# Edge stages of a graph network: attribute loads issued by ScalarE, a later place for tanh and GELU, ReLU on VectorE

**Profiler page.** One profiled execution on the slowest core, in us unless ns is written; L12 is line 12 of the kernel. 1 busy time (PEld: TensorE's weight loads), 2 busy tenths in 40 slices (PEclk: granted clock), 3 DMA queues, 4 the chain that ended last, 5 costly groups with the idle time before them and its releaser, 6 DMA issues. The chain is left out here.

```text
span 7441.9 us, 136661 instructions
## 1 busy us (share of the span) xinstructions
PE 5561.1 (75%) x29812; PEld 3816.2 (51%) x29813; DVE 4375.6 (59%) x15078; ACT 1760.2 (24%) x3492; POOL 3264.1 (44%) x3354
## 2 busy tenths in 40 slices
PE   3511788869666666666666499999999998699999
PEld 3411344447533343333343266666666666587877
DVE  7887777761278888888887544444444443422222
ACT  0000688840122222222222222222222221100000
POOL 0100400000177777777777177777777775000000
PEclk9975778779888888888887677777777776899999
DMA  1060232236444444444445122222222223476666
GB/s 36 4 232 10 101 103 101 100 117 264 147 90 92 91 91 91 92 91 91 91 91 87 23 47 47 47 47 47 47 47 47 47 47 32 155 264 232 259 238 228
DMA packets 1052582, 764.67 MB, mean 103 GB/s; under 512 B 868977, under 2 KB 978241, under 8 KB 1032914
## 3 DMA queue, kind: packets, MB, share of 16 engines
q1 hardware_dynamic: 896866, 509.55, 23.8%
q0 software_dynamic: 131808, 243.11, 13.9%
q10 hardware_dynamic: 23776, 10.58, 0.5%
HBM read 657.77 MB, written 143.22 MB: 108 GB/s over the span
## 5 line engine op out<-in xcount | busy, mean ns | idle before, releaser
L1794 POOL DMA_INDIRECT rows<-node_rows_wide,idx_ring x1612 | 1552.9, 963 | 511.7 <-issue 490.1
L1794 POOL DMA_INDIRECT rows<-node_rows,idx_ring x1612 | 1524.7, 946 | 492.6 <-issue 491.1
L1843 PE MATMUL ps_sum<-hots,act_ring 128*97 128x128 f32 x3224 | 576.6, 335 | 776.8 <-DVE hots L1828 727.4
L1843 PEld LDWEIGHTS ps_sum<-hots,act_ring 128*97 128x97 f32 x3224 | 468.9, 202 | 1079.9 <-DVE accT L1837 1055.8
L1370 PE MATMUL ps_conv<-conv_rows,adj_ring 128*128 128x288 bf16 x7497 | 942.5, 288 | 47.8 <-DMA adj_ring<-adjacency 25.0
L1837 DVE TENSOR_TENSOR accT<-accT,ps_sum 97x128 f32 (+1 forms) x3224 | 910.7, 282 | 5.2 <-PE ps_sum L1843 4.0
L1370 PEld LDWEIGHTS ps_conv<-conv_rows,adj_ring 128*128 128x128 f16 x7497 | 738.6, 99 | 236.6 <-issue 25.8
L1870 PE MATMUL ps_e<-w1e,aT 128*128 128x384 f32 x1612 | 792.9, 627 | 21.9 <-DVE aT L1905 21.9
L1140 PE MATMUL ps_blocks<-end_hot 128*128 128x256 bf16 x2800 | 674.2, 409 | 112.9 <-DVE end_hot L1120 104.5
L1120 DVE TENSOR_TENSOR end_hot<-iota_h,lanes 128x1536 bf16<-128x1536 bf16 x700 | 631.0, 964 | 157.0 <-ACT ps_blocks L1168 89.1
L1950 PEld LDWEIGHTS ps_w<-w2w,hid 97*128 97x128 f32 x3224 | 480.9, 229 | 471.3 <-issue 382.4
(11 more groups left out here) (331 smaller groups left out, 6206.8 us busy)
## 6 DMA issues: line engine op xcount, KB each, us to landing
adj_ring<-adjacency SPq DMA_DIRECT2D x144, 2176.0 KB, 7.8
adjacency<-panels SPq DMA_DIRECT2D x588, 128.0 KB, 1.7
idx_ring<-sorted_pairs SPq DMA_DIRECT2D x1612, 1.0 KB
attr_ring<-sorted_attr SPq DMA_DIRECT2D x1612, 16.0 KB
rows<-node_rows_wide,idx_ring POOLq DMA_INDIRECT x1612
attr_ring<-sorted_attr SPq DMA_DIRECT2D x1612, 8.5 KB
rows<-node_rows,idx_ring POOLq DMA_INDIRECT x1612
sorted_attr<-in_edge_attr SPq DMA_DIRECT2D x5, 5000.0 KB
```

The costliest lines, as they stand in the source:

```text
L1794: g.indirect_dma_start(out=rows[:, r, j, 0:width], out_offset=None, in_=table, in_offset=bass.IndirectOffsetOnAxis(ap=idx, axis=0)).then_i ...
L1843: last = pe.matmul(ps_sum[0:M, r % 2, j, :], what(r, j), hots[:, r % 2, j, :], start=True, stop=True)
```

**Old kernel.**

| what | value |
|---|---|
| time, median of 3 | 7439.56 us (7436.9 to 7450.12) |
| profiled execution, own time | 7443.64 us |
| its span | 7441.9 us |
| granted TensorE clock, mean | 0.812 |
| busy: PE / DVE / ACT / POOL | 75% / 59% / 24% / 44% |
| gated stage, 3000 to 3700 us: PE, DVE, ACT, POOL busy | 437.49, 574.81, 169.51, 531.44 us |
| filter stage, 4500 to 5000 us: PE, DVE, ACT, POOL busy | 465.68, 229.43, 118.45, 378.11 us |
| granted clock in these two stretches | 0.82, 0.75 |
| filter stage, matmul of the first layer (`ps_e`, L1943) | 774 ns, two for each group |
| filter stage, matmul of the second layer (`ps_w`, L1950) | 325 ns mean of 3224, eight for each group |
| filter stage, matmul of the sums (`ps_sum`, L1843) | 352 ns mean of 3224, eight for each group |
| filter stage, VectorE's one-hot (L1831) and addition (L1837) | 295 and 283 ns, four of each for each group |

**Computes.**

```python
# layer 1, gated: 32 attributes per edge
edge_input = concatenate([x[src], edge_attr], axis=-1)
messages = gelu(edge_input @ mW1 + mb1) @ mW2 + mb2
gates = sigmoid(gelu(edge_input @ gW1 + gb1) @ gW2 + gb2)
aggregated = segment_sum(messages * gates, dst, num_segments=N)

# layer 2, filter: 17 attributes per edge
h = relu(edge_attr @ W1.T + b1)
w = h @ W2.T + b2
agg = segment_sum(w * x[src], dst, num_segments=N)
```

**Modification.** In both stages the loop over the four attribute loads moves from SyncE's queue to ScalarE's, as the last step of a turn, and SyncE keeps the index loads. In the gated stage tanh and GELU take lags of 5 and 4 in ScalarE's list instead of 3 and 2, the copy of the indices 4 instead of 0, and tanh no longer waits for an earlier gate. In the filter stage the copy of the turned attributes takes a lag of 4 instead of 0, and ReLU becomes a `max` with 0 on VectorE, as the last step of its turn.

```diff
+                def rows_of(q, engine):
+                    return nc.values_load_multi_w_load_instructions(
+                        tile_row[0:1, dyn(q * G, G)], [engine], min_val=0, max_val=PADDED,
+                        skip_runtime_bounds_check_because="clamped to the last tile's row")[1]
+
+                def attributes(eng, engine, q, r):
+                    for j, row in enumerate(rows_of(q, engine)):
+                        if kind == "gated":
+                            to = attr_ring[j * EA:(j + 1) * EA, r, :, :]
+                            of = attr_a_h[dyn(row, P), :].rearrange("(c i) f -> i c f", i=EA)
+                        else:
+                            to, of = attr_ring[:, r, j, 0:EB], attr_b_h[dyn(row, P), :]
+                        eng.dma_start(to, of).then_inc(attr_ready[r].sem, 16)
+
+                def load_attributes(a, q, turn, r):
+                    past(a, rows_used, q - (GPI - 1))
+                    attributes(a, ACTE, q, r)
...
                     def load(q, turn, r):
                         past(sp, rows_used, q - (GPI - 1))
...
-                        for j, row in enumerate(rows_of(q)):
-                            if kind == "gated":
-                                to = attr_ring[j * EA:(j + 1) * EA, r, :, :]
-                                of = attr_a_h[dyn(row, P), :].rearrange("(c i) f -> i c f", i=EA)
-                            else:
-                                to, of = attr_ring[:, r, j, 0:EB], attr_b_h[dyn(row, P), :]
-                            sp.dma_start(to, of).then_inc(attr_ready[r].sem, 16)
...
                         def tanh(q, turn, r):
                             past(a, logits, q + 1)
-                            past(a, gate1, q - 2)
...
-                        turns(a, [(tanh, 3), (gelu, 2), (keep, 0)])
+                        a.wait_ge(copied.sem, 16 * COPIES)
+                        turns(a, [(tanh, 5), (gelu, 4), (keep, 4),
+                                  (lambda q, t, r: load_attributes(a, q, t, r), 0)])
...
                     @block.scalar
                     def _(a):
-                        def relu(q, turn, r):
-                            past(a, edge_mm, q + 1)
-                            past(a, edge_mm2, q - 1)
-                            a.activation(hid[0:D, r % 2, :], ps_e[0:D, r % 2, :], ACT.Relu).then_inc(edge_act.sem, 1)
-                        turns(a, [(lambda q, t, r: keep_attrT(a, q, t, r, KB, edge_mm), 0), (relu, 1)])
+                        turns(a, [(lambda q, t, r: keep_attrT(a, q, t, r, KB, edge_mm), 4),
+                                  (lambda q, t, r: load_attributes(a, q, t, r), 0)])

                     @block.vector
                     def _(v):
+                        def relu(q, turn, r):
+                            past(v, edge_mm, q + 1)
+                            past(v, edge_mm2, q - 1)
+                            v.tensor_scalar(hid[0:D, r % 2, :], ps_e[0:D, r % 2, :], 0.0, None,
+                                            ALU.max).then_inc(edge_act.sem, 1)
...
-                        turns(v, [(lambda new, old: hots_and_adds(v, new, old), 4, 5), (times, 3)])
+                        turns(v, [(lambda new, old: hots_and_adds(v, new, old), 4, 5), (times, 3), (relu, 1)])
```

More of the change, by code:

```diff
@@ L1748, in _ @@
                 def _(sp):
[L1749 to L1755, removed]
                     def load(q, turn, r):
@@ L1762, in load @@
                             past(sp, fields, q - (GPI - 1))
-                            for j, row in enumerate(rows_of(q)):
+                            for j, row in enumerate(rows_of(q, SP)):
                                 sp.dma_start(idx_ring[:, r, j, :], pairs_h[dyn(row, P), :])\
```

**Effect.** New time over old: 1.0211, so slower.

The changed kernel takes 7600.91 us (median of eight, 7571.87 to 7619.73) for 7440.33 us before: the ratio is 1.0211, 95% interval 1.0193 to 1.0228. That is 160.6 us slower. The profiled execution has a span of 7584.6 us, 142.7 us over that of before, and a mean granted clock of 0.803 for 0.812.

What follows compares the result with a forecast made beforehand. The prediction held both edge stages to be paced by GpSimd's gathers, four per group of 512 edges. A gain of 15 us in the gated stage and a loss of 5 us in the filter stage gave 7,429 us, range 7,395 to 7,475.

Steps and rivals of the forecast that it cites:

- 15 us gained in the gated stage: Gated stage: moving attribute loads off SyncE halves its issue time, so most steady index waiting, worth 10 to 20 us, goes.
- 5 us, at most 10, lost in the filter stage: Filter stage: the copy queued behind attribute loads makes a loop level with the gathers; up to 10 us lost, 5 us summed.
- the gathers' length as fixed: Gated stage: each gather takes 963 ns plus about 0.30 us of issue, so 403 groups cost at least 2,036 us.
- less waiting of GpSimd for indices: Gated stage: GpSimd's 21.6 us of waiting for indices mostly goes once SyncE no longer issues attributes.
- The loop in the filter stage: Filter stage: copy (0.59 us) behind loads (1.89 us plus about 0.6 us) that wait for the multiplication; about 10 us per two groups.
- the gathers' 10.0 us for two groups: Filter stage: GpSimd's gathers set the pace, 10.0 us for two groups, at least 2,015 us for the stage.
- The way to the other side: Filter stage: loop through ScalarE's queue takes 5.2 us per group instead of 5.0; 80 us lost, kernel 7,505 us; slower 0.24.
- VectorE has room for it: Filter stage: VectorE stands 2.31 us per group waiting for gathered rows, so it can take ReLU from ScalarE.

**Why the prediction was wrong.**

The prediction was 7,429 us (7,395 to 7,475): 15 us gained in the gated stage, and 5 us, at most 10, lost in the filter stage. The kernel took 7600.91 us, 160.6 us more than before; 27.8 us were gained up to the end of the gated stage and 159.1 us lost from there to the end of the filter stage. **The cause of the loss is one wait in the filter stage: ScalarE's attribute loads wait for VectorE's multiplication, and the copy of the turned attributes, which TensorE needs, stands behind them in ScalarE's queue.** With these loads waiting for the transposes instead, and nothing else altered, the kernel took 7424.49 us, 176 us less; with the loads back on SyncE and the copy at its old place it took 7432.15 us. TensorE's wait for the copy was 251.5 us in the changed kernel and 2.4 us without that wait.

**The gated stage.** The prediction took the gathers' length as fixed and counted on less waiting of GpSimd for indices, 15 us. The direction was right and the size too small. With the gated stage changed and the filter stage as before, the kernel took 7418.47 us for 7446.41 us, 28 us less. GpSimd's idle time fell by 16 us (511.7 to 495.7), which is what was forecast. The gathers also got shorter, by 18 us in all (963 to 952 ns, 1,612 of them), which was not foreseen and whose cause is open. Of these 34 us some 28 reached the end of the stage.

**The loop in the filter stage.** The prediction saw the copy queue behind the loads and the loads behind the multiplication, and put the loop, from one multiplication to that of two groups later, at about 10 us. Where TensorE waits for the copy the trace shows 10.07 us, at a granted clock of 0.84. The step that failed came next. The 10 us were set beside the gathers' 10.0 us for two groups and found level, so 5 us, at most 10, were to be lost. The measured loss is 159.1 us.

But 5.0 us per group is a mean that TensorE keeps up with only by alternating. At half the clock (granted 0.50, or 1.2 GHz) it takes 6.46 us per group without a pause, in both kernels; at full clock (2.4 GHz) the kernel before made up for it with 3.40 us per group. The rings of six groups bridge the difference, so GpSimd waited for indices for 1.4 us in the whole stage. The loop allows no such catching up. Before, 176 of 402 groups began their first layer less than 4 us after the group ahead, in the changed kernel 3, and with the loads waiting for the transposes instead 180. Groups that were late stay late, the rings run dry, and GpSimd waits 176.2 us. The mean becomes (6395.7 - 4221.2) / 403 = 5.40 us per group from the first to the last gather. The prediction worked with TensorE's mean durations, in which both levels are mixed, and so couldn't see that the loop had to keep up with 3.40 us.

The clock takes a part as well. In the changed kernel groups that follow one another at some 5.05 us do so at a granted clock of 0.84 (4820 to 4840 us, TensorE busy for 16.85 of 20 us). TensorE's own steps lie in the loop, so a lower clock lengthens it: eight sums take 1.04 us in one group and 1.92 us in the next. How long the loop would be at full clock throughout was not measured. That the wait and not the clock alone costs the time is seen after a slow stretch: at 0.82 the kernel before does 108 matmuls in 20 us, at 0.80 the changed one 84.

**The way to the other side.** As the strongest way to be wrong the prediction named this very loop, at 5.2 us per group instead of 5.0, with a loss of 80 us in the filter stage. It is the one that happened. Its price was half of what was lost, for the same reason: it too set the loop beside the mean of 5.0 us. A slower kernel had got a chance of 0.24.

**The queue.** "ACT/DVE are strict FIFO", says the Trainium skill in "TensorE: Matmul & The Clock Gate", section "Architectural detail: the array is 16× 32×32, not 1× 128×128". The trace agrees: the copy's input was ready at 4824.00, and it started at 4824.96, right behind the loads. The Trainium skill says in "DMA: Bandwidth & Descriptors", section "Issuing engines are not separate DMA queues", that issuing DMAs from several engines only saves time on the sequencer. The trace agrees as far as that time goes, which moves from one queue to the other: four loads took 1.89 us on SyncE and take 1.82 us on ScalarE. What changes is who stands behind them.

**ReLU on VectorE.** The prediction said that VectorE has room for it, at no cost. That was not quite right. With the loads on SyncE, ReLU on VectorE took 7432.15 us and ReLU on ScalarE 7418.47 us, some 14 us apart, with intervals that still overlap; the gathers, 954 ns for 946, are 13 us longer in all. With the loads on ScalarE and the wait in place the difference was 53 us (7600.91 to 7548.14), about a third of the loss. That ReLU delays VectorE's next turn, and with it the multiplication in the loop, would fit, but wasn't tested by itself.

**What to carry to other kernels.**

Before a DMA issue moves to another engine's queue, write down what the issue waits for and what stands behind it there: a wait for a late consumer, put ahead of an early producer, closes a loop between engines. Choose the loosest wait that is still safe; here a load needed only the last reader of its slot (the transposes), and waiting for that instead was worth 176 us. And compare such a loop with the fastest rate that a stage needs, not with its mean: where an engine alternates between two speeds, a loop at the mean rate takes away the catching up.

**What the runs showed of the hardware.**

TensorE's granted clock kept falling to 0.50 in the filter stage although the engine was hardly idle: in the kernel before it is 0.99 from 4300 to 4320 us, with 18.88 us of 20 busy, 0.84 in the next 20 us with 17.10 us busy, and 0.50 from 4340 to 4360 us, with all 20 us busy. The level of a whole stage (0.75 before, 0.74 after) says little of this.

A gather's mean length on GpSimd differs with the work beside it: 946 ns in the filter stage with ReLU on ScalarE, and 953 to 954 ns in both kernels that have ReLU on VectorE and no waiting gathers; in the gated stage 963 ns before and 950 to 952 ns in the kernels with the new order. From 4600 to 5400 us, 17 of 639 gathers took over 0.97 us before, and 74 of 635 with the loads on SyncE and ReLU on VectorE; all 91 ran while VectorE made one-hots, and of the other gathers fewer than half did. Why was not tested.
